# Eighteen expert tiles plus four loose slots, with the loose slots' weights fetched and moved past x

### What is the reference?

```python
x = x + L0(x, cond)   # base projection + low-rank experts, weighted by cond
# L1: mixture of experts; each b uses its top 2 of 8 experts, all its 32 tokens alike
w, sel = top_k(softmax(cond), 2);  w = w / w.sum(-1)
for e in range(8):
    out += dense_w[:, e] * (gelu(x @ gate[e]) * (x @ up[e])) @ down[e]   # 128 -> 512 -> 128
out += (gelu(x @ sh_gate) * (x @ sh_up)) @ sh_down                       # shared expert
x = x + out
# L2: one 128x128 matrix for each b, mixed from 8 groups
w_bot = einsum('bg,got->bot', cond, weight * mask)
x = x + einsum('bnt,bot->bno', x, w_bot) + bias
# L3: expert argmax(cond[b]) for each b: (silu(x @ up.T + bu) * (x @ gate.T + bg)) @ down.T + bd
x = x + L3(x)
```

### What does the change do?

The tiles become 18. An expert gets its whole tiles, and the tiles left over of the 18 go to the experts with the largest remainders; what is still without a place (at most four blocks) goes to four loose slots. The four experts' weights of the loose slots are fetched from DRAM into half of `arena` (`wl`). For them x is stationary (32 columns for each slot) and the weights move, as in L3; their parts are spread over the steps i = 4 to 7, with two extra turns by transposes, on ScalarE and VectorE as well. The mask multiply of the L2 weights moves from GpSimd to VectorE, its inputs are fetched ahead of all the experts' weights, and `mix` begins one step earlier. The fetches of the L3 weights are put in another order: the first eight after the loose slots' last use of `wl`, the last sixteen together after the last tile's weights are copied.

```diff
-N1 = (B * TOP_K + E * (GB - 1)) // GB
+N1 = 18
 S1 = N1 * GB
+SA = S1 + GB
...
-MIX = 1
+MIX = 0
+LOOSE = MIX + GB
...
+        wl = arena[:, 0:early].rearrange("p (j n) -> p j n", j=GB)
+        gll, hl, yl, xl = lead[:, 0:I1], lead[:, I1:2 * I1], lead[:, 2 * I1:2 * I1 + P], lead[:, 2 * I1 + P:2 * I1 + 2 * P]
+        htl = gll
...
-            for e in range(2):
-                sp.dma_start(exw[:, e, :], expert_d[e]).then_inc(in_ex[e], 16)
             sp.dma_start(lm, l2w_d).then_inc(in_l2, 16)
             sp.dma_start(mask, mask_d).then_inc(in_l2, 16)
-            for e in range(2, E):
+            for e in range(E):
...
-            sp.wait_ge(tab3_ready, 1)
-            e = experts3(0)
-            load_weights(0, e)
             for n in range(E):
                 sp.wait_ge(in_ex[n], 16)
                 sp.sem_inc(ex_there, 1)
-            load_biases(0, e)
+            sp.wait_ge(tabs_ready, TABLES)
+            loose = registers(sp, "loose", GB)
+            for n, e in enumerate(load(sp, loose, tab_e[0:1, N1:N1 + GB], EXPERT)):
+                sp.dma_start(wl[:, n, :], expert_d[ds(e, 1)].rearrange("o p n -> p (o n)")).then_inc(in_loose, 16)
+            sp.wait_ge(tab3_ready, 1)
+            load_biases(0, experts3(0))
             write_planes(0)
-            e = experts3(1)
-            load_biases(1, e)
+            load_biases(1, experts3(1))
             read_planes(0)
             write_planes(1)
-            e = experts3(2)
-            load_biases(2, e)
+            load_biases(2, experts3(2))
             read_planes(1)
             sp.wait_ge(mix_done, 2 * GB)
-            e = experts3(1)
-            load_weights(1, e)
-            e = experts3(3)
-            load_biases(3, e)
-            for part in range(2, 4):
-                e = experts3(part)
-                if part == 3:
-                    for u in range(2):
-                        sp.wait_ge(wg_ready[u], N1 // 2)
-                        sp.wait_ge(wu_ready[u], N1 // 2)
-                        sp.wait_ge(wd_ready[u], N1 // 2)
-                else:
-                    for u in range(2):
-                        tiles = (LAST_USE[GB - 1] - u) // 2 + 1
-                        sp.wait_ge(wg_ready[u], tiles)
-                        sp.wait_ge(wu_ready[u], tiles)
-                        sp.wait_ge(wd_ready[u], tiles)
-                load_weights(part, e)
+            load_weights(1, experts3(1))
+            load_biases(3, experts3(3))
+            e = experts3(0)
+            sp.wait_ge(yl_done, 1)
+            load_weights(0, e)
+            e = experts3(2)
+            for u in range(2):
+                sp.wait_ge(wg_ready[u], N1 // 2)
+                sp.wait_ge(wu_ready[u], N1 // 2)
+                sp.wait_ge(wd_ready[u], N1 // 2)
+            load_weights(2, e)
+            load_weights(3, experts3(3))
...
-            pool.wait_ge(in_l2, 16 * 2)
-            for c in range(2):
-                cols = slice(c * 512, (c + 1) * 512)
-                nc.gpsimd.tensor_tensor(lm[:, cols], lm[:, cols], mask[:, cols], ALU.mult).then_inc(masked, 1)
...
+            loose = registers(pool, "loose", GB)
+            for j, off in enumerate(load(pool, loose, tab_off[0:1, S1:SA], TOKEN[0:GB])):
+                nc.gpsimd.tensor_copy(xl[:, j * S:(j + 1) * S], x1[:, ds(off, S)]).then_inc(xl_ready, 1)
...
+                if i == LOOSE + 1:
+                    act.wait_ge(gl_done, 1)
+                    nc.scalar.activation(gll, pm[0][:], ACT.Gelu_apprx_tanh).then_inc(gll_ready, 1)
+                if i == LOOSE + 2:
+                    act.wait_ge(htl_done, 1)
+                    nc.scalar.copy(htl, pm[0][:]).then_inc(htl_ready, 1)
+                if i == LOOSE + 3:
+                    act.wait_ge(yl_done, 1)
+                    nc.scalar.copy(yl, pm[1][:, 0:P]).then_inc(yl_ready, 1)
...
+            def mask_half(c):
+                dve.wait_ge(in_l2, 16 * 2)
+                cols = slice(c * 512, (c + 1) * 512)
+                V.tensor_tensor(lm[:, cols], lm[:, cols], mask[:, cols], ALU.mult).then_inc(masked, 1)
             shared_mult(0)
+            mask_half(0)
...
-            link(V.tensor_reduce(nt[:], ctmp[:], AX, ALU.add))
-            link(V.tensor_tensor(cumt[:], nt[:].unsqueeze(1).broadcast_to([B, E, E]),
-                                 k("cum").rearrange("p (e f) -> p e f", f=E), ALU.mult))
+            link(V.tensor_reduce(full[:], ctmp[:], AX, ALU.add))
+            V.tensor_reduce(fsum[:], full[:], AX, ALU.add).then_inc(chain, 1)
+            links[0] += 1
+            link(V.scalar_tensor_tensor(rest[:], full[:], -float(GB), cnt[:], ALU.mult, ALU.add))
+            link(V.scalar_tensor_tensor(key[:], rest[:], float(E), k("neg_e"), ALU.mult, ALU.add))
+            link(V.tensor_tensor(above[:], key[:].unsqueeze(1).broadcast_to([B, E, E]),
+                                 key[:].unsqueeze(2).broadcast_to([B, E, E]), ALU.is_gt))
+            link(V.tensor_reduce(order[:], above[:], AX, ALU.add))
+            shared_mult(1)
+            mask_half(1)
+            link(V.tensor_scalar(extra[:], order[:], fsum[:, 0:1], float(N1), ALU.add, ALU.is_lt))
+            link(V.tensor_tensor(parts[:, 0, :], full[:], extra[:], ALU.add))
+            link(V.scalar_tensor_tensor(rest[:], parts[:, 0, :], -float(GB), cnt[:], ALU.mult, ALU.add))
+            link(V.tensor_scalar(parts[:, 1, :], rest[:], 0.0, None, ALU.max))
+            link(V.tensor_tensor(cumt[:], parts[:].unsqueeze(2).broadcast_to([B, 2, E, E]),
+                                 k("cum").rearrange("p (e f) -> p e f", f=E).unsqueeze(1).broadcast_to([B, 2, E, E]),
+                                 ALU.mult))
             link(V.tensor_reduce(cum[:], cumt[:], AX, ALU.add))
-            shared_mult(1)
-            link(V.tensor_tensor(st[:], cum[:], nt[:], ALU.subtract))
-            link(V.scalar_tensor_tensor(st4[:], st[:], float(GB), pm[0][0:B, RANK:RANK + E], ALU.mult, ALU.add))
-            link(V.scalar_tensor_tensor(pos[:], st4[:], 1.0, sel[:], ALU.add, ALU.mult))
-            link(V.tensor_tensor(eq[:], pos[:].unsqueeze(1).broadcast_to([B, S1, E]),
-                                 k("slot").unsqueeze(2).broadcast_to([B, S1, E]), ALU.is_equal))
+            rank = pm[0][0:B, RANK:RANK + E]
+            V.tensor_tensor(shift[:], rank, cnt[:], ALU.subtract).then_inc(chain, 1)
+            links[0] += 1
+            link(V.scalar_tensor_tensor(late[:], parts[:, 0, :], -float(GB), rank, ALU.mult, ALU.add))
+            V.scalar_tensor_tensor(at_tile[:], cum[:, 0, :], float(GB), late[:], ALU.mult, ALU.add).then_inc(chain, 1)
+            links[0] += 1
+            link(V.scalar_tensor_tensor(at_loose[:], cum[:, 1, :], float(S1), shift[:], ALU.add, ALU.add))
+            link(V.tensor_tensor(shift[:], at_loose[:], at_tile[:], ALU.subtract))
+            link(V.scalar_tensor_tensor(shift[:], late[:], 0.0, shift[:], ALU.is_ge, ALU.mult))
+            link(V.tensor_tensor(shift[:], shift[:], at_tile[:], ALU.add))
+            link(V.scalar_tensor_tensor(pos[:], shift[:], 1.0, sel[:], ALU.add, ALU.mult))
+            link(V.tensor_tensor(eq[:], pos[:].unsqueeze(1).broadcast_to([B, SA, E]),
+                                 k("slot").unsqueeze(2).broadcast_to([B, SA, E]), ALU.is_equal))
...
+            def add_loose(offs):
+                dve.wait_ge(ytl_done, 1)
+                for u in range(2):
+                    dve.wait_ge(y_added[u], (LOOSE + 4) * GB)
+                for j in range(GB):
+                    past(dve, loose_added, j)
+                    V.scalar_tensor_tensor(x2[:, ds(offs[j], S)], pm[1][:, P + j * S:P + (j + 1) * S],
+                                           wslot[:, S1 + j:S1 + j + 1], x2[:, ds(offs[j], S)],
+                                           ALU.mult, ALU.add).then_inc(loose_added, 1)
...
+                if i == LOOSE:
+                    dve.wait_ge(gll_ready, 1)
+                    dve.wait_ge(ul_done, 1)
+                    V.tensor_tensor(hl, pm[1][:], gll, ALU.mult).then_inc(hl_ready, 1)
+                if i == LOOSE + 2:
+                    dve.load(loose, tab_off[0:1, S1:SA])
+                if i == LOOSE + 3:
+                    add_loose(values(dve, loose, TOKEN[0:GB]))
...
+            def loose_gate_up():
+                pe.wait_ge(in_loose, 16 * GB)
+                pe.wait_ge(xl_ready, GB)
+                pe.wait_ge(plane_ready, 2 * GB)
+                for lo, bank_, done in ((0, pm[0], gl_done), (I1, pm[1], ul_done)):
+                    for j in range(GB):
+                        last = mm(bank_[j * S:(j + 1) * S, :], xl[:, j * S:(j + 1) * S], wl[:, j, lo:lo + I1],
+                                  start=True, stop=True)
+                    last.then_inc(done, 1)
+            def loose_turn():
+                pe.wait_ge(in_wide, 16)
+                pe.wait_ge(hl_ready, 1)
+                for c in range(C1):
```

(92 more changed lines are left out.)

### What does the profiler show before the change?

One profiled execution on the slowest core, in us unless ns is written; L12 is line 12 of the kernel. 1 busy time (PEld: TensorE's weight loads), 2 busy tenths in 40 slices (PEclk: granted clock), 3 DMA queues, 4 the chain that ended last, 5 costly groups with the idle time before them and its releaser, 6 DMA issues.

```text
span 122.0 us, 3306 instructions
## 1 busy us (share of the span) xinstructions
PE 116.3 (95%) x948; PEld 82.3 (67%) x948; DVE 79.3 (65%) x230; ACT 56.7 (46%) x104; POOL 22.1 (18%) x104
## 2 busy tenths in 40 slices
PE   6999999999999999999999999999999999999961
PEld 4433444344999969696969999999999422444430
DVE  1544699995557696778777667667675456765550
ACT  4400311127667546466564677667643624333430
POOL 3000080012222212222222222223200023112000
PEclk9999999999999999999999999999999999999999
DMA  4899999999980000039449995999999999990111
GB/s 118 304 372 403 426 429 427 419 412 404 405 194 19 5 0 5 3 85 259 115 115 207 215 343 159 198 200 357 399 320 247 390 411 409 415 350 28 43 32 38
DMA packets 14450, 29.53 MB, mean 242 GB/s; under 512 B 1728, under 2 KB 7008, under 8 KB 14432
## 3 DMA queue, kind: packets, MB, share of 16 engines
q1 hardware_dynamic: 14432, 29.31, 72.2%
HBM read 26.68 MB, written 2.62 MB: 240 GB/s over the span
## 4 chain that ended last, share of the span: by engine, by line
PE 94%; DVE 1%; issue 1%; ACT 1%; DVEq 0%; ACTq 0%
PE pg L770 17%; PE py L785 16%; PE pu L776 16%; PE pg L856 7%; PE pg L739 5%; PE py L749 5%; PE pu L742 5%; PE pm L811 3%; PE py L873 3%; PE pu L864 2%; PE pg L717 2%; PE pu L713 2%; PE pm L842 2%; PE py L730 2%; PE pm L848 1%; PE py L719 1%
## 5 line engine op out<-in xcount | busy, mean ns | idle before, releaser
L412 ACT COPY wt<-expert_sb 128x512 f32 x44 | 26.8, 618 | 14.6 <-PE pu L776 8.5
L374 POOL COPY xg<-x 128x32 f32 x88 | 14.8, 214 | 55.5 <-PE pu L776 46.2
L770 PEld LDWEIGHTS pg<-xg,wt 128*128 128x128 f32 x176 | 21.5, 192 | 3.8 <-issue 3.8
L770 PE MATMUL pg<-xg,wt 128*128 128x128 f32 x176 | 23.7, 277 | 0.0
L785 PE MATMUL py<-hb,wt 128*128 128x128 f32 x176 | 23.4, 276 | 0.0
L776 PE MATMUL pu<-xg,wt 128*128 128x128 f32 x176 | 23.2, 275 | 0.0
L604 DVE TENSOR_TENSOR hb<-pu,gl 128x512 f32<-128x512 f32 x22 | 15.2, 691 | 10.5 <-PE pu L776 7.4
L785 PEld LDWEIGHTS py<-hb,wt 128*128 128x128 f32 x176 | 21.4, 192 | 0.2
L619 DVE SCALAR_TENSOR_TENSOR x<-py,wslot,x 128x32 f32 x88 | 16.0, 244 | 8.4 <-PE py L785 7.1
L776 PEld LDWEIGHTS pu<-xg,wt 128*128 128x128 f32 x176 | 21.4, 192 | 0.0
L425 ACT ACTIVATE gl<-pg 128x512 f32<-128x512 f32 x22 | 13.1, 598 | 10.2 <-PE pg L770 9.9
(11 more groups left out here) (110 smaller groups left out, 101.9 us busy)
## 6 DMA issues: line engine op xcount, KB each, us to landing
expert_sb<-expert_dram SPq DMA_DIRECT2D x8, 768.0 KB, 12.8
arena<-l3w_dram SPq DMA_DIRECT2D x16, 384.0 KB, 12.1
expert_sb<-l3w_dram SPq DMA_DIRECT2D x16, 384.0 KB, 9.3
b<-l3b_dram SPq DMA_DIRECT2D x32, 80.0 KB, 5.5
mix_dram<-arena SPq DMA_DIRECT2D x16, 128.0 KB, 3.2
wmix<-mix_dram SPq DMA_DIRECT2D x4, 512.0 KB, 6.7
shared_sb<-shared_dram SPq DMA_DIRECT2D x1, 768.0 KB, 6.6
arena<-l2w_dram SPq DMA_DIRECT2D x1, 512.0 KB, 9.6
```

Source lines behind the costliest of these rows:

```text
L374: nc.gpsimd.tensor_copy(xg[u][:, j * S:(j + 1) * S], x1[:, ds(offs[u * GB + j], S)]).then_inc(xg_ready[u], 1)
L412: return nc.scalar.copy(wt[u][:, lo:lo + I1], exw[:, ds(e, 1), lo:lo + I1].rearrange("p o n -> p (o n)"))
L770: last = mm(pg[u][:, c * TT:(c + 1) * TT], wt[u][:, c * P:(c + 1) * P], xg[u][:], start=True, stop=True)
```

### How long did it take before?

| | before |
|---|---|
| median of 3 runs | 123.27 us (123.03 to 123.47) |
| profiled execution, its own time | 123.79 us |
| span of the trace | 122.0 us |
| PE, PEld busy | 116.3 (95%), 82.3 (67%) us |
| DVE, ACT, POOL busy | 79.3 (65%), 56.7 (46%), 22.1 (18%) us |
| granted TensorE clock, every slice | 1.00 |
| chain that ended last, by engine | PE 94%, DVE 1%, ACT 1%, issue 1% |
| shared expert on PE | 11.07 to about 30.1 us |
| expert tiles (and mix) on PE | about 30.1 to 94.84 us |
| tail: L2, L3 | 94.84 us to the end |
| GpSimd's mask multiply (L365) | starts at 15.52, 2.49 us for both halves |
| DVE idle between 26.0 and 31.4 us | 0.26, 0.86, 0.61, 0.37 us |
| fetches of L3 weights into `expert_sb` | issued from 88.4 to 98.5 us, 16 of 384 KB |
| GB/s in the five slices from 94.6 to 109.8 us | 390, 411, 409, 415, 350 |
| first matmul of the last group q in L3 | 114.74 us |

### What was predicted before the run?

TensorE was taken to bound the kernel where the change acts: 123.27 - 10.7 (four tiles fewer) + 4.2 (loose work) + 1.5 (later first tile) = 118.3 us, range 116.5 to 120.6.

### Did it help?

The kernel now needs 1.4% more time.

The changed kernel takes 125.17 us (124.93 to 125.65, 4 runs) against 123.23 us (123.03 to 123.47, 4 runs) of the kernel before: ratio 1.0141, 95% interval 1.0109 to 1.0174. It is 1.9 us slower where 4.9 us faster was forecast. The profiled execution took 125.65 us, its span is 123.4 us (122.0 before).

What follows compares the result with a forecast made beforehand.

Steps and rivals of the forecast that it cites:

- The tail keeps its length: In the tail, sixteen weight fetches from near 86 us, 6.3 MB at 410 GB/s, end near 102 us, ahead of the last groups.
- strongest way to be slower: TensorE waits in four loose steps and late L3 weights in the tail, 3 us lost to each, ending at 124.3 us.
- The chance of 0.04: Chance given to the changed kernel being slower, beside 0.94 for faster and 0.02 for within 0.3%.
- Four tiles fewer, -10.7 us: On TensorE's path, a tile costs three pieces of 0.89 us, 2.68 us; four fewer take 10.7 us off.
- the loose work, +4.2 us: On TensorE, gate and up, turns and down of the loose slots, with losses at changes of kind, add 4.2 us.
- The front, +1.5 us: While the tables are made, VectorE's longer routing chain, less what it gets back, starts the first tile some 1.5 us later.
- The 1.9 us back from GpSimd: At the front, two VectorE operations of 1.20 and 1.00 us return to 0.2 us once the mask multiply leaves GpSimd.

### Why was the prediction wrong?

The prediction was 118.3 us, 116.5 to 120.6, and the kernel took 125.17 us against 123.23 us before. In what follows group 0, group 1 and so on are L3's groups of four b, in the order in which TensorE does them.

**The main cause of the measured outcome.** The loose slots' weights lie in the half of `arena` that the L3 weights of groups 0 and 1 had to themselves. So those eight fetches (3.1 MB), issued from 15.08 us on before, now follow the loose slots' last use of that place and the last biases, from 84.1 us. Group 1 waited for them, starting at 100.22 us instead of about 96.6 (90.45 us, when the tiles were done, and the 6.1 us that the kernel before takes from there), and the granted clock then fell to half for groups 1 and 2. Two runs remove these late fetches and keep 18 tiles, loose matmuls and longer tables: with the fetches early again and no loose weights fetched the kernel took 119.18 us, with them left out and the loose weights fetched 119.53 us. The reverse, the kernel before with only these fetches late, took 128.68 us, 5.0 us more than its 123.66 us on that chip. The 5.6 us between 125.17 and 119.53 us are then some 3 us of waiting (122.82 us with the clock held at full and the last eight fetches left out, against 119.53 us) and 2.3 us of half clock (125.16 against 122.82 us); the figures are of different chips, so this split is an estimate.

**The step that failed: "The tail keeps its length".** The sum there took the sixteen last fetches alone, 6.3 MB from 86 us at 410 GB/s, to 102 us. The diff puts eight more just ahead of them in the same stream, and those are the ones that L3 needs first. Measured, the eight were issued from 84.13 to 88.18 us and the last of them landed at 100.18 us, 3.6 us after group 1 could have used it; the sixteen were issued from 89.64 us, and the stream ended near 114 us. The rate was too high as well: the DMA engines, busy all the time, moved 305 GB/s from 84.1 to 92.5 us and some 400 GB/s only from there on.

The prediction named late fetches of L3 weights as half of its strongest way to be slower, at 3 us, with 3 us more for waits of the loose steps, 124.3 us in all. The first half is what happened and cost 5.6 us, the second cost one wait of 0.55 us, so it is luck that 124.3 us lies only 0.9 us from the measurement. The chance of 0.04 was too small. Counting bytes, 9.4 MB from 84 us at 410 GB/s, gives 107 us for the end. It still puts the first eight at 92 us, ahead of group 1; the time that a fetch takes to land in a busy queue has to be added, and the sixteen last fetches of the kernel before show it, 9.3 us in the median. From the last issue at 88.2 us that gives 97.5 us as an estimate, later than the 96.6 us at which group 1 could have begun.

**Four tiles fewer, -10.7 us, and the loose work, +4.2 us: right.** Tiles still take 2.68 us. From the first tile to the late shared matmul it went from 64.60 to 58.27 us, 6.3 us less against 6.5 forecast. The loose matmuls stood 1.92, 0.60, 1.08 and 0.27 us in the timeline, with no idle time before them. Near the end VectorE's additions of the loose results, 1.40 us, held back a product that TensorE then waited 0.55 us for; this small wait is in the 58.27 us.

**The front, +1.5 us: right in kind, somewhat small.** The first tile began 2.1 us later in the profiled execution. TensorE's first shared matmul had started 0.3 us late already (11.41 against 11.07 us), so the longer chain of table operations made about 1.8. In the two runs without the late fetches it made 1.8 us as well (10.71 to 31.50 and 10.86 to 31.65 us, against 11.07 to 30.08 before). TensorE waited once for it, 1.71 us up to 21.94 us, for the shared expert's third product on VectorE. The forecast's sum has a slip: fourteen operations at 0.2 us and two mask multiplies at 0.6 us are 4.0 us and not 4.2, which makes the term 1.3 us.

**The 1.9 us back from GpSimd: right.** Before, two small VectorE operations took 1.20 and 1.00 us during GpSimd's mask multiply (15.52 to 18.01 us), and one between them, with an operand in PSUM, took 0.15 us:

```profile
16.84 0.15 DVE L556 SCALAR_TENSOR_TENSOR st<-st,pm 32x8 f32<-32x8 f32 x1
17.02 1.00 DVE L557 SCALAR_TENSOR_TENSOR pos<-st,sel 32x8 f32<-32x8 f32 x1
```

With the multiply on VectorE the like operations take 0.15 us each. The Trainium skill, "SBUF — State Buffer", section "Who interferes with whom", says that a VectorE instruction with two SBUF inputs contends with a GpSimd instruction that reads SBUF, and one with at most one SBUF input, outside the 2-port modes, doesn't; these three operations agree. The mask multiply on GpSimd was not put back alone, so that it caused the 1.20 and 1.00 us is read from the timeline and not shown by a run.

**The half clock: not in the sum.** The clock was 1.00 in every slice before, and the prediction had no term for it. In the changed kernel TensorE was idle 1.44 us ahead of group 0 and 2.20 us ahead of group 1; the clock averaged 0.67 in the second of these and 0.50 from 100.2 to 104 us, and 8 matmul records took 1.93 us instead of 1.06. With matmuls of zeros put in both gaps, as filler, and the last eight fetches left out the mean clock was 1.00 in all four runs, against 0.958 to 0.971 with the fetches left out alone. The Trainium skill, "TensorE: Matmul & The Clock Gate", section "What's actually happening", says that "the default state is throttled, and activity releases the throttle"; the filler runs agree.

**What the half clock cost.** It isn't simply added to the wait. With filler alone the kernel took 125.74 us, no better, as groups 6 and 7 then waited 0.29 and 1.60 us for the last fetches. With the last eight fetches left out as well, the filler was worth 2.3 us (125.16 against 122.82 us). So two limits lie side by side in this tail: the first groups' wait with the clock loss after it, and the end of the DMA stream. Of these runs only the two that have the first eight fetches early or not at all are free of both.

**What stays open.** The biases held SyncE's queue until 83.2 us, while the loose slots' last use of `arena` ended at 80.5. How much is won with the first eight fetches ahead of those biases was not tried. What makes up the 12 us that the last of the eight took to land is shown in part: in those 12.0 us the DMA engines were busy throughout and moved 357 GB/s, 4.3 MB, more than the 3.1 MB of all eight, which points to queueing behind other transfers. How much each of these held it up was not followed.

### What carries over to other kernels?

When a change borrows a buffer, list every transfer that used to land in it, with its new earliest start, and add up the bytes ahead of it in the queue and its own up to its first use; the first users count, not only the last. A change that takes time off TensorE brings the data needs of later stages forward by as much: here group 1's by 4.2 us, just when the stream that serves it got 3.1 MB longer. When a wait and a slow clock are found in one stretch, mend the wait: filler alone moved the time to the next limit.

### What was not expected of the hardware?

- An idle TensorE of 1.44 and 2.20 us, 1.7 us of work apart, was followed by a granted clock of 0.50 until about 105 us. In the kernel with the last eight fetches left out the matmuls at 96.32 us ran at 0.50 already, and only one idle stretch of 1.86 us and two of 0.27 us came ahead of them. With the first fetches late in the kernel before, the clock was still 1.00 after idle stretches of 0.91 and 2.21 us and fell only near 105.5 us. The profiled execution of the kernel before, with no idle stretch over 0.5 us in its tail, kept 1.00.
- The eight late fetches of 384 KB took 8.2 to 12.0 us from issue to landing in the changed kernel, with the DMA engines busy throughout at 349 GB/s. In the kernel before with the same fetches late, the last of them took 13.1 us.
- Fetching another 3.1 MB near 30 us, when the engines had nearly fallen idle (32 GB/s from 27.8 to 30.9 us), cost at most some 0.4 us (119.53 against 119.18 us, intervals of the ratios overlapping).
